# First batch's attention inputs loaded under the projections, last batch's parts stored by the loading queue

**Profiler page.** One profiled execution on the slowest core, in us unless ns is written; L12 is line 12 of the kernel. 1 busy time (PEld: TensorE's weight loads), 2 busy tenths in 40 slices (PEclk: granted clock), 3 DMA queues, 4 the chain that ended last, 5 costly groups with the idle time before them and its releaser, 6 DMA issues. The chain is left out here.

```text
span 1986.8 us, 39794 instructions
## 1 busy us (share of the span) xinstructions
PE 1708.5 (86%) x10124; PEld 1013.0 (51%) x10125; DVE 1364.6 (69%) x3897; ACT 1036.2 (52%) x2065; POOL 541.6 (27%) x700
## 2 busy tenths in 40 slices
PE   5883899999969959999999999787296999999986
PEld 3552444444446636565556555476253555555544
DVE  3674677777626748899889999444443777887745
ACT  1332566666635549999999999534131222222221
POOL 0113112121215421133213321155075212121066
PEclk9985899999989989999999999899598999999989
DMA  4998455554447653434333443278122111111174
GB/s 130 270 265 200 88 95 98 92 101 89 69 136 245 220 161 78 102 67 101 91 98 66 101 99 83 61 246 273 39 79 65 53 55 55 55 55 55 45 229 152
DMA packets 361335, 231.71 MB, mean 117 GB/s; under 512 B 220260, under 2 KB 335340, under 8 KB 361196
## 3 DMA queue, kind: packets, MB, share of 16 engines
q1 hardware_dynamic: 339892, 162.22, 32.0%
q0 software_dynamic: 21376, 68.70, 12.0%
HBM read 150.69 MB, written 79.76 MB: 116 GB/s over the span
## 5 line engine op out<-in xcount | busy, mean ns | idle before, releaser
L703 DVE CUSTOM_DVE_ANT_0 xa_neg<-xa_sc,kx_bias 128x512 f32<-128x512 f32 x512 | 337.3, 687 | 63.7 <-PE xa_sc L658 55.3
L750 ACT ACTIVATE xa_prob<-xa_neg,xa_nmax 128x512 f32<-128x512 f32 x512 | 352.5, 722 | 28.1 <-DVE xa_nmax L703 25.1
L668 PE MATMUL xa_ptp<-k_ident,xa_prob 128*128 128x128 f32 x2048 | 314.0, 276 | 3.0 <-ACT xa_prob L750 2.0
L668 PEld LDWEIGHTS xa_ptp<-k_ident,xa_prob 128*128 128x128 f32 x2048 | 251.2, 142 | 65.4 <-issue 20.5
L1011 DVE CUSTOM_DVE_ANT_0 sa_neg<-sa_sc,kf_causal 128x128 f32<-128x128 f32 (+3 forms) x512 | 232.5, 488 | 69.6 <-PE sa_sc L945 62.4
L1045 ACT ACTIVATE sa_pT<-sa_st 128x512 f32<-128x512 f32 (+3 forms) x512 | 204.6, 439 | 131.1 <-PE sa_st L973 91.7
L2048 PE MATMUL ex_hp<-xk_w,ex_xgT 128*128 x576 | 261.1, 596 | 0.0
L658 PE MATMUL xa_sc<-xa_ks,xa_qs 96*128 96x512 bf16 x512 | 198.5, 388 | 28.8 <-DMA xa_ks<-scratch_parts 28.7
L736 ACT COPY xa_pT<-xa_ptp 128x512 f32<-128x512 f32 x320 | 183.2, 573 | 0.0
L945 PE MATMUL sa_sc<-sa_ks,sa_qs 96*128 96x128 bf16 (+3 forms) x512 | 154.2, 313 | 19.3 <-DMA sa_ks<-scratch_parts 17.8
L2048 PEld LDWEIGHTS ex_hp<-xk_w,ex_xgT 128*128 128x128 f32 x576 | 104.7, 192 | 104.6 <-issue 104.6
(11 more groups left out here) (244 smaller groups left out, 2910.4 us busy)
## 6 DMA issues: line engine op xcount, KB each, us to landing
scratch_qkv<-ps_qkv SPq DMA_DIRECT2D x32, 384.0 KB, 3.0
scratch_parts<-ps_parts POOLq DMA_DIRECT2D x32, 384.0 KB, 3.8
scratch_parts<-pc_parts POOLq DMA_DIRECT2D x32, 384.0 KB, 2.7
scratch_ys<-ex_ysb SPq DMA_DIRECT2D x72, 128.0 KB, 1.7
ps_src<-scratch_qkv SPq DMA_DIRECT2D x64, 128.0 KB, 4.3
kx_mask<-in_mask_Bx1xSxS_ik_dram SPq DMA_DIRECT2D x8, 1024.0 KB
rt_raw<-in_L_ffn_w_dram SPq DMA_DIRECT2D x16, 512.0 KB
sa_qs<-scratch_parts SPq DMA_DIRECT2D x32, 192.0 KB, 3.0
```

The source lines that it names most:

```text
L668: last = nc.tensor.transpose(ptp[:, i % NPT, kt * P:(kt + 1) * P], prob[:, i % NP_, kt * P:(kt + 1) * P], k["ident"][:])
L703: nc.vector.tensor_tensor_reduce(out=neg[:, j % NA], in0=sc[:, bank_of(j)], in1=bias[:, t], scale=-1.0, scalar=HUGE, op0=ALU.add, op1=ALU. ...
L750: nc.scalar.activation(prob[:, j % NP_], neg[:, j % NA], ACT.Exp, bias=nmax[:, j % NM:j % NM + 1], scale=-1.0).then_inc(prob_done, 1)
```

**Old kernel.**

| | us |
|---|---|
| median of three executions | 1982.52 |
| lowest and highest | 1981.02, 1986.88 |
| profiled execution, its own time | 1989.46 |
| span of the profiled execution | 1986.8 |
| busy in the span: PE, DVE, ACT, POOL | 1708.5, 1364.6, 1036.2, 541.6 |
| from the first scores of the causal attention to the last | 191.2 to 539.3 |
| from the first scores of the cross attention to the last | 741.6 to 1264.0 |

**Task.**

```python
def attn(inputs, W_qkv, b_qkv, W_out, b_out):            # causal
    x = (inputs @ W_qkv + b_qkv).reshape(B, HEADS, S, -1)
    q, k, v = jnp.split(x, 3, axis=-1)
    qk = jnp.einsum('bhse,bhte->bhst', q, k) * (2 * HIDDEN) ** (-0.5)
    mask = jnp.triu(jnp.full((S, S), -jnp.inf), k=1)
    sa = jnp.einsum('bhst,bhte->bhse', jax.nn.softmax(qk + mask, axis=-1), v).reshape(B, S, -1)
    return sa @ W_out + b_out

def xattn(query, key, value, adj, mask, ...):             # Q, K, V: linear layers, split into heads
    scores = jnp.einsum('bhqd,bhkd->bhqk', Q, K) / jnp.sqrt(D) + adj
    weights = jax.nn.softmax(jnp.where(mask == 0, -jnp.inf, scores), axis=-1)
    return (weights applied to V) @ Wo.T + bo

x = x + attn(layernorm(x), ...)
x = x + xattn(layernorm(x), ctx, ctx, adj, mask, ...)
x = x + ffn(layernorm(x), ...)        # top 2 of 8 experts, and a shared one
```

**Modification.** The tiles of queries, keys and V of both attentions (and the causal stage's constant tile `later`) are taken out of the attention and held from the projection on. In each projection SyncE, after its own loads, waits until the first batch's parts are stored, and then issues the first batch's attention loads: all four quads of stacks and V in `project_self`, two quads in `project_cross`. The four stores of the last batch's parts are issued by SyncE behind them, instead of by GpSimd. The constants that GpSimd writes at the start of an attention are written at the start of the projection. The loads at the start of each attention are dropped. The rest of the diff, left out, passes tiles and semaphores.

```diff
@@ -275,7 +275,7 @@
-def project_self(nc, w, k, scratch):
+def project_self(nc, w, k, scratch, held):
...
@@ -352,17 +353,42 @@
                 load(sp, 0)
                 steps(sp_step)(sp)
 
+                for u in range(U):
+                    sp.wait_ge(parts_out[u], 16)
+                for q in range(NQUAD):
+                    load_causal(sp, scratch, held, 0, q)
+                sp.wait_ge(held["ones_done"], 1)
+                for q in range(NQUAD):
+                    load_causal_v(sp, scratch, held, 0, q)
+                for u in range(U):
+                    sp.wait_ge(lo_done, (B - 1) * U + u + 1)
+                    sp.dma_start(scratch["parts"][B - 1, u % 2, (u // 2) * P:(u // 2 + 1) * P], parts[:, u]
+                                 ).then_inc(last_out, 16)
+                sp.wait_ge(last_out, 16 * U)
+
             @block.gpsimd
             def _(pool):
+                def make_constants(pool):
+                    v, ks, later, later_done = held["v"], held["ks"], held["later"], held["later_done"]
+                    nc.gpsimd.memset(v[:].rearrange("p q n e -> p (q n e)"), 1.0).then_inc(held["ones_done"], 1)
+                    pool.wait_ge(held["ones_done"], 1)
+                    nc.gpsimd.memset(ks[NS * HD:].rearrange("p q h s -> p (q h s)"), 1.0).then_inc(later_done, 1)
+                    pool.wait_ge(later_done, 1)
+                    nc.gpsimd.memset(later[:], 0.0).then_inc(later_0, 1)
+                    pool.wait_ge(later_0, 1)
+                    nc.gpsimd.affine_select(out=later[:], in_=later[:], compare_op=ALU.is_ge, fill=FILL, base=0,
+                                            pattern=[[1, P]], channel_multiplier=-1).then_inc(later_done, 1)
+
                 def batch(b):
                     for u in range(U):
                         wait_apart(pool, k, lo_done, b * U + u + 1)
                         pool.dma_start(scratch["parts"][bass.ds(b, 1), u % 2, (u // 2) * P:(u // 2 + 1) * P].rearrange(
                             "o p c s -> (o p) c s"), parts[:, u]).then_inc(parts_out[u], 16)
 
-                over_batches(pool, batch)
+                make_constants(pool)
+                over_batches(pool, batch, B - 1)
                 for u in range(U):
-                    pool.wait_ge(parts_out[u], 16 * B)
+                    pool.wait_ge(parts_out[u], 16 * (B - 1))
 
             def turn_xn(pe, b):
                 pe.wait_ge(xnT_done, b * DK)
@@ -474,6 +500,19 @@
 
 
 
+def hold_stacks(nc, ctx, tag, n, v_shape, extra=0):
+
+    s = Scope(nc, ctx, tag)
+    held = {"scope": s}
+    for name in ("qs", "ks"):
+        held[name] = s.sb(name, [NS * HD + extra, n, QUAD, S], BF16)
+    held["v"] = s.sb("v", v_shape)
+    for name in ("q_in", "k_in", "v_in"):
+        held[name] = [s.sem(f"{name}{i}") for i in range(n)]
+    held["ones_done"] = s.sem("ones_done")
+    return held
+
+
 def load_stacks(sp, parts, b, q, slot, stacks):
 
     hs = slice(q * QUAD * HD, (q + 1) * QUAD * HD)
@@ -487,7 +526,21 @@
                              "o (h e) s -> (o e) h s", e=HD)).then_inc(sem[slot], 16)
 
 
-def attention_cross(nc, w, k, scratch):
+def load_cross(sp, scratch, held, b, q):
+
+    load_stacks(sp, scratch["parts"], b, q, q % 2, ((held["qs"], Q_SLOTS, held["q_in"]),
+                                                    (held["ks"], K_SLOTS, held["k_in"])))
+
+
+def load_cross_v(sp, scratch, held, b, q):
+
+    vrows = scratch["v"].rearrange("(b t p) (q h e) -> b q t p h e", b=B, p=P, h=QUAD, e=HD)
+    for t in range(TT):
+        sp.dma_start(held["v"][:, q % 2, :, t, 0:HD], vrows[bass.ds(b, 1), q, t].rearrange("o p h e -> (o p) h e")
+                     ).then_inc(held["v_in"][q % 2], 16)
+
+
+def attention_cross(nc, w, k, scratch, held):
 
 
 
@@ -559,27 +612,17 @@
                 emit(eng, B - 1, range(UNITS, UNITS + 2 * QU), False)
             return run
 
-        parts = scratch["parts"]
-        vrows = scratch["v"].rearrange("(b t p) (q h e) -> b q t p h e", b=B, p=P, h=QUAD, e=HD)
         orows = scratch["o"].rearrange("(b t p) (q f) -> b q p t f", b=B, p=P, q=NQUAD)
 
         with nc.Block() as block:
-            def load_quad(sp, b, q):
-                load_stacks(sp, parts, b, q, q % 2, ((qs, Q_SLOTS, q_in), (ks, K_SLOTS, k_in)))
-
-            def load_v(sp, b, q):
-                for t in range(TT):
-                    sp.dma_start(v[:, q % 2, :, t, 0:HD], vrows[bass.ds(b, 1), q, t].rearrange("o p h e -> (o p) h e")
-                                 ).then_inc(v_in[q % 2], 16)
-
             def loads(sp, b, first, last=False):
                 for q in range(NQUAD):
                     if not (first and q < 2):
                         sp.wait_ge(sc_done, b * UNITS + (q - 1) * QU)
-                        load_quad(sp, b, q)
+                        load_cross(sp, scratch, held, b, q)
                     if not (first and q < 2):
                         sp.wait_ge(pv_done, b * NQUAD + q - 1)
-                    load_v(sp, b, q)
+                        load_cross_v(sp, scratch, held, b, q)
                     if q == 1:
                         if not last:
                             if not first:
@@ -602,9 +645,6 @@
 
             @block.sync
             def _(sp):
-                for q in range(2):
-                    load_quad(sp, 0, q)
-                sp.wait_ge(ones_done, 1)
                 loads(sp, 0, True)
                 load_shared_biases(sp)
                 with sp.Fori(1, B - 1) as b:
@@ -614,7 +654,6 @@
 
             @block.gpsimd
             def _(pool):
-                nc.gpsimd.memset(v[:].rearrange("p a h t e -> p (a h t e)"), 1.0).then_inc(ones_done, 1)
                 def fill_masked(b):
 
@@ -759,7 +798,19 @@
         s.end()
 
 
-def attention_causal(nc, w, k, scratch):
+def load_causal(sp, scratch, held, b, q):
+
+    load_stacks(sp, scratch["parts"], b, q, q, ((held["qs"], Q_SLOTS, held["q_in"]), (held["ks"], K_SLOTS, held["k_in"])))
+
+
+def load_causal_v(sp, scratch, held, b, q):
+
+    vrows = scratch["qkv"].rearrange("(b q n p) f -> b q p n f", b=B, q=NQUAD, p=P)
+    sp.dma_start(held["v"][:, q, :, 0:HD], vrows[bass.ds(b, 1), q, :, :, 2 * HD:3 * HD].rearrange(
+        "o p n e -> (o p) n e")).then_inc(held["v_in"][q], 16)
+
+
+def attention_causal(nc, w, k, scratch, held):
 
 
...
@@ -853,13 +899,6 @@
                     ahead(b, 0)
                     ahead(b, 1)
 
-                for q in range(2):
-                    load(sp, 0, q)
-                sp.wait_ge(ones_done, 1)
-                for q in range(NQUAD):
-                    if q >= 2:
-                        load(sp, 0, q)
-                    load_v(sp, 0, q)
                 ahead(0, 1)
                 turn(1)
                 with sp.Fori(2, B) as b:
@@ -873,15 +912,6 @@
             @block.gpsimd
             def _(pool):
                 pool.sem_inc(o_free, 2)
-                nc.gpsimd.memset(v[:].rearrange("p q n e -> p (q n e)"), 1.0).then_inc(ones_done, 1)
-                pool.wait_ge(ones_done, 1)
-                nc.gpsimd.memset(ks[DEPTH:DEPTH + NC].rearrange("p q h s -> p (q h s)"), 1.0).then_inc(later_done, 1)
-                pool.wait_ge(later_done, 1)
-                nc.gpsimd.memset(later[:], 0.0).then_inc(later_0, 1)
-                pool.wait_ge(later_0, 1)
-                nc.gpsimd.affine_select(out=later[:], in_=later[:], compare_op=ALU.is_ge, fill=FILL, base=0,
-                                        pattern=[[1, P]], channel_multiplier=-1).then_inc(later_done, 1)
-
                 def store(b, q):
                     wait_apart(pool, k, o_done, b * NQUAD + q + 1)
                     pool.dma_start(orows[bass.ds(b, 1), q].rearrange("o p n e -> (o p) n e"),
@@ -1107,8 +1137,24 @@
                 with sp.Fori(1, B) as b:
                     load(b)
 
+                for u in range(U):
+                    sp.wait_ge(parts_out[u], 16)
+                for q in range(2):
+                    load_cross(sp, scratch, held, 0, q)
+                sp.wait_ge(v_out, 16)
+                sp.wait_ge(held["ones_done"], 1)
+                for q in range(2):
+                    load_cross_v(sp, scratch, held, 0, q)
+                for u in range(U):
+                    which, g = UNIT[u]
+                    sp.wait_ge(lo_done, (B - 1) * U + u + 1)
+                    sp.dma_start(scratch["parts"][B - 1, which, g * P:(g + 1) * P], parts[:, u]).then_inc(last_out, 16)
+                sp.wait_ge(last_out, 16 * U)
+
             def store_parts(pool, b, u):
                 which, g = UNIT[u]
+                if isinstance(b, int) and b == B - 1:
+                    return
                 wait_apart(pool, k, lo_done, b * U + u + 1)
                 pool.dma_start(scratch["parts"][bass.ds(b, 1), which, g * P:(g + 1) * P].rearrange("o p c s -> (o p) c s"),
                                parts[:, u]).then_inc(parts_out[u], 16)
@@ -1132,6 +1178,7 @@
                     for u in range(2, U):
```

(50 more changed lines are left out.)

**After the run.** New time over old: 0.9959, so close to no change.

The kernel takes 1974.75 us (median of 8, 1972.06 to 1979.71) where the kernel before takes 1982.56 (median of 8, 1981.02 to 1989.42): ratio 0.9959, 95% interval 0.9944 to 0.9975. On 1982.56 us that is 8.1 us less, 5.0 to 11.1. The profiled execution has a span of 1977.5 us, 9.3 less than the one of before.

What follows compares the result with a forecast made beforehand. It took both attention stages to begin with a stall of last projection stores, barrier, first loads and first score. Terms -6.2 - 0.5 + 7.1 - 4.0 = -3.6 us took 1982.5 to 1979 us, range 1973 to 1985.

Steps and rivals of the forecast that it cites:

- the likeliest case: Whole kernel: the time stays within 0.3% of the kernel before, chance 0.61.
- a queue that issues its loads 5 us faster: Causal boundary: SyncE issues loads as fast as the first quads, stores leave 5 us earlier, kernel takes 1974 us; no own chance.
- The cross loads, 6.2 us: Cross boundary: first loads made under the projection remove the 6.2 us between first load issue and TensorE's start.
- The stores' other queue, 0.5 us: Cross boundary: the last stores leave with their data ready, and their other queue saves 0.5 us more.
- The later causal start, 7.1 us: Causal boundary: loads end near 188.6, stores about 191.5, so scores start near 198.3, 7.1 us later than before.
- The idea that the stores suffer by their place behind the loads: Causal boundary: four stores queued behind the loads, on busy transfer engines, go out until about 191.5 us.
- The row maxima, 4.0 us back: Causal scores: TensorE's 4.8 us wait for row maxima behind the last V load shrinks, giving 4 us back.

**Why the time fell by 8 us, and where the prediction was off.**

The main cause: the cross boundary, between the start of VectorE's last split in `project_cross` and the first cross score, went from 15.6 to 4.6 us. 11.0 us went there, more than the whole gain of 8.1 us (5.0 to 11.1). Some 6 us of them are the loads that no longer start behind the barrier; the other 5 came with the last stores' move to SyncE's queue, and 4.0 of these are one instruction: GpSimd's DRAIN, with which it ends its part of the stage, took 3.99 us before and held up the barrier, and now runs under the last batch. With the cross part of the change alone the kernel was 9.9 us faster than before (6.7 to 13.1); with the causal part alone it was 3.0 us slower (0.6 to 5.6). With the last stores moved and no load pulled ahead it was 11.3 us faster (8.3 to 14.5), so the whole change isn't shown to be better than this part of it.

The prediction said 1979 us, 3.6 less than before, as a sum of four terms, and no change over 0.3% as the likeliest case. The time, 1974.75, lies in its range of 1973 to 1985; the reduction of 0.41% is more than double the one forecast, and it isn't the likeliest case. That the range holds it is in part luck: the prediction had put 1974 to a queue that issues its loads 5 us faster, and the loads took 20.0 us of issue against a forecast of 20.5. Point by point:

- *The cross loads, 6.2 us.* Right. They ran in the shadow of the last batch of the projection. With the early loads alone the cross boundary went from 15.6 to 9.7 us, with the early loads on top of the moved stores from 10.6 to 4.6.
- *The stores' other queue, 0.5 us.* This is the step that failed. The prediction allowed 0.5 us for another queue and named no measurement for it; the landings differ by about that (a store of 384 KB by GpSimd's queue landed 2.8 us after its issue at this boundary, one by SyncE's 2.4). The price was in the barrier, which the prediction took as it was. From the end of the last store's issue to the first instruction behind the barrier passed 7.6 us before and 3.4 after. Before, GpSimd waited for its stores until 730.4 us and then ran its DRAIN from 730.6 to 734.6, when every other engine was done. With the last batch's stores on SyncE's queue its DRAIN ran from 720.7 to 724.4, and SyncE, with a DRAIN of 7 ns, came last at 727.2. With only the stores moved, both boundaries shrank, by 5.0 us (cross) and 4.1 us (causal). With the changed kernel's own stores, and GpSimd made to wait for them at the end of the stage, 3.7 and 4.4 us came back at the two boundaries and the kernel took what it took before (ratio 0.9998, 0.9987 to 1.0009); GpSimd's DRAIN was then again the last thing at both. What sets the length of the DRAIN is open. In the projections it took 0.33 us less with four stores fewer (2.68 and 2.36 us, 3.99 and 3.65), but at the end of both attentions, where GpSimd also issues 32 stores, it took 0.23, and 0.04 in the stage ahead of the projections, where it issues none.
- *The later causal start, 7.1 us.* The mechanism was right, the size too large: the boundary grew from 14.7 to 19.4 us, 4.7 more. The last of the four stores had been issued 14.6 us behind the start of the last split, against a forecast of 15.0. But the way from there to the first score had been taken from the kernel before (6.8 us, counted from the start of the last issue, 6.2 from its end), where GpSimd came last and 2.68 us of it were its DRAIN; it was 4.8 us (188.60 to 193.37). This is the same error as in the point above. The idea that the stores suffer by their place behind the loads was half wrong: with the stores back on GpSimd's queue the boundary was still 16.7 us, because SyncE was then issuing V loads until 191.62.
- *The row maxima, 4.0 us back.* Right, a bit small: the wait of 4.80 us vanished and the causal scores took 343.5 us instead of 348.1.
- *Left out: the constants.* GpSimd's memset of three partitions of keys (6.92 us) now runs beside VectorE's first norm. One VectorE instruction took 2710 ns where the longest before took 414, and TensorE's first transpose began at 27.4 us instead of 25.2. That these 2.2 us reach the end isn't shown: the last split of `project_self` began at 174.0 us in this trace, 2.5 earlier than before, and at 176.2 to 178.4 in four other traces with the early memset. The Trainium skill, page "SBUF — State Buffer", section "SBUF: two separate sides", says that a VectorE instruction in a mode that uses two ports and a GpSimd instruction need the same pair of ports, an exclusive lock that whichever starts first holds for its whole instruction. The trace agrees: VectorE's instruction, begun at 24.54, is held until the memset ends at 27.10. Not every VectorE instruction was: those of the norm's statistics, under the same memset, took 1.40 us for four, as before.

The Trainium skill, page "DMA: Bandwidth & Descriptors", section "Specifications", gives about 1 us to the first byte by GpSimd's path and 0.6 by SyncE's. By it the queue's change is an estimated 0.4 us. The landings here agree, 2.8 against 2.4 us. The boundary, 5.0 us shorter with the stores alone moved, shows that the transfer isn't what the change of queue was worth.

The first cross score came 13.2 us earlier in the changed kernel's trace, in these parts: -2.5 (last split of `project_self`, not explained), +4.7 (causal boundary), -4.6 (causal scores), +0.2 (up to the last split of `project_cross`), -11.0 (cross boundary). The causal side as a whole is no gain: 362.9 us from the last split to the last score, 362.8 before. With only the stores moved it was 360.2.

The rest of the two traces doesn't speak on the change. From the last cross score to the end the changed kernel's trace takes 729.6 us and that of before 722.8, and six other kernels with the same code there 719.4 to 725.7. In the long one TensorE was granted 0.78 of its full clock in the last 30 us of the routing's output products (the lower of its two levels, 1.2 GHz, from 1337.2 to 1350.9 us, after a stretch from 1305 in which it was busy for 25.6 of 32 us), and 1.00 in the same stretch before. The length of the cross scores, 516.9 to 522.9 us over the eight traces, wasn't explained.

**What to carry to other kernels.**

Price a barrier by which engine comes to it last and by what that engine does between its last wait and the barrier, not by the transfer that it waits for: here GpSimd's DRAIN took 2.4 to 4.0 us behind the projections, SyncE's 7 ns, and to let GpSimd finish early was worth about as much as hiding the loads. Look the DRAIN up for the stage in question, as the same number of GpSimd's stores left 2.68 us in one stage and 0.23 in another. Before loads are pulled ahead of a barrier, add up what their queue has to issue and see when it has to be done; 20 us of loads behind a queue that was busy until 9 us before the last split ended only moved the wait. Constants that are written earlier need a place where they don't hold up VectorE; which of its instructions they hold up shows in the trace.

**What was not expected of the hardware.**

- GpSimd's DRAIN at the end of a stage took 3.65 to 3.99 us in `project_cross`, where it had issued 44 or 48 DMAs, 2.36 to 2.68 in `project_self` (28 or 32), 0.23 in both attentions (32 each) and 0.04 in a stage without any. It took as long when GpSimd's own last DMA was 9 us old as when it was 3 us old. Where it came last in `project_cross`, 7.1 to 7.7 us passed from the end of the last store's issue to the next instruction, and 3.3 to 3.4 with GpSimd done early.
- A memset of only three partitions (3x8192, bf16) takes GpSimd 6.92 us, nearly four times the 1.80 us of one that fills 128 partitions of 2048 floats: it has four times as many elements in a partition. It held up a VectorE instruction for 2.3 us.
- With the last batch's stores on GpSimd's queue, a load of the stacks at the causal boundary landed 5.5 to 6.0 us after its issue (medians), and 2.8 to 3.4 us in the changed kernel. The four V loads behind them took SyncE 7.59 us to issue, and 4.33 in the changed kernel; GpSimd's last store had been issued 6 us before the first of them.
